# Causal masks added on TensorE, by identity-times-triangle matmuls, in place of VectorE and GpSimd masking

**Trace summary.** One profiled execution on the slowest core, in us unless ns is written; L12 is line 12 of the kernel. 1 busy time (PEld: TensorE's weight loads), 2 busy tenths in 40 slices (PEclk: granted clock), 3 DMA queues, 4 the chain that ended last, 5 costly groups with the idle time before them and its releaser, 6 DMA issues.

```text
span 1947.4 us, 39726 instructions
## 1 busy us (share of the span) xinstructions
PE 1786.4 (92%) x11407; PEld 947.6 (49%) x11407; DVE 1200.1 (62%) x4108; ACT 1039.2 (53%) x2143; POOL 562.3 (29%) x654
## 2 busy tenths in 40 slices
PE   4899999999879999997999999999989999996798
PEld 2233333333334444443677777777734444443476
DVE  4888888888378888884222222222288898883334
ACT  1366666666636666765333433334346666664332
POOL 5112232213144445532100000000335455522022
PEclk9899999999979999999999999999989999997799
DMA  3821223331133333330000000000333333320232
GB/s 90 197 51 35 63 52 66 66 66 33 35 66 67 68 66 66 67 67 2 1 1 1 0 0 0 0 0 0 65 67 67 67 66 78 72 51 1 77 104 58
DMA packets 74538, 97.40 MB, mean 50 GB/s; under 512 B 11296, under 2 KB 65023, under 8 KB 69759
## 3 DMA queue, kind: packets, MB, share of 16 engines
q1 hardware_dynamic: 73726, 93.39, 21.6%
q0 software_dynamic: 640, 2.10, 0.4%
HBM read 54.79 MB, written 39.85 MB: 49 GB/s over the span
## 4 chain that ended last, share of the span: by engine, by line
PE 79%; DVE 6%; issue 5%; DMA 4%; SPq 3%; ACT 2%; POOL 1%; DVEq 0%; ACTq 0%; POOLq 0%
PE bank L1557 14%; PE bank L1564 14%; PE bank L1449 14%; PE bank L1464 14%; PE bank L1438 11%; PE bank L1405 4%; PE bank L1354 2%; DVE row_max L1054 2%; DMA stacks<-shift 1%; SPq L392 1%; PE bank L1425 1%; ACT work L788 1%; PE bank L1383 1%; DMA k_parts_dram<-k_parts 1%; PE bank L1369 1%
## 5 line engine op out<-in xcount | busy, mean ns | idle before, releaser
L788 ACT ACTIVATE work<-bank 128x512 f32<-128x512 f32 (+3 forms) x1536 | 675.0, 492 | 406.7 <-PE bank L1449 391.8
L1438 PE MATMUL bank<-stacks 112*128 112x512 bf16 (+3 forms) x1536 | 496.5, 336 | 42.9 <-DVE row_max L1051 15.0
L1051 DVE CUSTOM_DVE_ANT_0 bank<-bank,mask_q 128x512 f32<-128x512 f32 (+3 forms) x1024 | 479.7, 510 | 86.8 <-PE bank L1438 73.8
L1449 PE MATMUL bank<-stacks 128*128 128x512 bf16 (+3 forms) x1536 | 491.7, 334 | 36.9 <-ACT work L788 21.0
L1054 DVE TENSOR_REDUCE row_max<-bank 128x1 f32<-128x512 f32 x512 | 326.5, 681 | 76.1 <-PE bank L1438 73.1
L1449 PEld LDWEIGHTS bank<-stacks 128*128 128x128 bf16 x1536 | 152.5, 102 | 401.5 <-ACT work L788 305.5
L1464 PE MATMUL bank<-work,Vt 128*32 128x512 f32 (+3 forms) x3072 | 329.2, 500 | 7.1 <-ACT av_sb L794 3.0
L903 ACT ACTIVATE work<-bank,cols 128x512 f32<-128x512 f32 x256 | 176.0, 687 | 286.6 <-PE bank L1557 282.8
L1564 PEld LDWEIGHTS bank<-w_sb,work 128*128 128x128 f32 x2560 | 296.1, 192 | 26.5 <-issue 25.4
L1564 PE MATMUL bank<-w_sb,work 128*128 128x128 f32 x2560 | 299.3, 275 | 0.0
L1224 DVE SCALAR_TENSOR_TENSOR yr<-bank,combine,yr 128x128 f32 (+1 forms) x256 | 72.1, 344 | 343.9 <-PE bank L1564 343.9
(11 more groups left out here) (186 smaller groups left out, 1386.7 us busy)
## 6 DMA issues: line engine op xcount, KB each, us to landing
stacks<-q_parts_dram SPq DMA_DIRECT2D x48, 384.0 KB, 6.0
stacks<-k_parts_dram SPq DMA_DIRECT2D x48, 384.0 KB, 5.5
q_parts_dram<-q_parts SPq DMA_DIRECT2D x48, 192.0 KB, 2.8
w_sb<-in_L_ffn_e_w_dram SPq DMA_DIRECT2D x32, 256.0 KB, 3.0
q_parts_dram<-q_parts SPq DMA_DIRECT2D x48, 128.0 KB, 2.8
stacks<-shift SPq DMA_DIRECT2D x384, 2.0 KB
k_parts_dram<-k_parts SPq DMA_DIRECT2D x32, 192.0 KB, 5.2
k_parts_dram<-k_parts SPq DMA_DIRECT2D x32, 128.0 KB, 4.7
```

The source lines that it names most:

```text
L788: act.activation(probs(ph, step)[:, n, :], bank_k(ph, u)[:, 0:w], ACT.Exp, scale=SCALE).then_inc(s["exp_done"], 1)
L1051: dve.tensor_tensor_reduce(bank_q(ph, v)[:, 0:w], bank_q(ph, v)[:, 0:w], mask_q[:, S - w:S], 1.0, NEG, ALU.add, ALU.max, row_max[:, at:at ...
L1438: pe.matmul(bank_q(ph, v)[:, 0:w], Qs[q][h % 2][0:SHIFT_ROW, h // 2, c * P:(c + 1) * P], Ks[q][0:SHIFT_ROW, h // 2, 0:w], start=True, stop ...
L1449: pe.matmul(bank_k(ph, u)[:, 0:S - lo], Ks[q][:, h // 2, c * P:(c + 1) * P], Qs[q][h % 2][:, h // 2, lo:S], start=True, stop=True).then_in ...
```

**Old kernel.**

| what | value |
|---|---|
| median of 3 runs | 1951.95 us (1948.44 to 1956.43) |
| profiled execution | 1947.4 us (its span) |
| TensorE matmul busy | 1786.4 us, 92% |
| VectorE busy | 1200.1 us, 62% |
| ScalarE busy | 1039.2 us, 53% |
| GpSimd busy | 562.3 us, 29% |

**Task.**

```python
att = jnp.einsum('bhqd,bhkd->bhqk', q, k) * hd ** (-0.5)
causal = jnp.tril(jnp.ones((T, T), bool))
att = jnp.where(causal, att, -jnp.inf)
att = jax.nn.softmax(att, axis=-1)
y = jnp.einsum('bhqk,bhkd->bhqd', att, v).transpose(0, 2, 1, 3).reshape(Bb, T, C)
return y @ wo + bo
```

**Change tried.** Two 128x128 bf16 triangles are built at the start, with -1e30 where a score is masked. In the causal layers each score matmul leaves its accumulation open, and a second matmul, identity times triangle over 128 columns, adds the mask into the diagonal block of the same bank. VectorE takes a plain maximum, GpSimd's select is gone, and weighing runs 9 steps behind the first pass in place of 10 (which also moves the head selection, the projection of v and the output projection by one step).

```diff
@@ -84,7 +84,8 @@
         ident = sb("ident", [P, P])
         identb = sb("identb", [P, P], BF16)
 
-        mask_q = sb("mask_q", [P, S])
+        mask_q = sb("mask_q", [P, P], BF16)
+        mask_k = sb("mask_k", [P, P], BF16)
         head_sel = sb("head_sel", [P, 36])
         ones8 = sb("ones8", [E, P])
         blockdiag = sb("blockdiag", [P, H])
@@ -248,7 +249,7 @@
                      "qf_ready", "q_copied", "kf_ready", "k_copied", "q_split_chain", "k_split_chain", "q_split",
                      "k_split", "q_spilled", "k_spilled", "q_stacked", "k_stacked", "v_ready", "scores_q", "max_done",
                      "shift_half", "shift_split", "max_T", "shift_copied", "shift_rows0", "shift_rows1", "scores_k",
-                     "exp_done", "masked", "av_done", "av_copied", "heads_sel", "recip_done", "y_ready", "yT_done",
+                     "exp_done", "av_done", "av_copied", "heads_sel", "recip_done", "y_ready", "yT_done",
                      "yT_copied", "out_proj", "bias_added", "residual_done", "mv_chain") + more
             return {n: sem(f"{tag}_{n}") for n in names}
 
@@ -322,7 +323,7 @@
 
         def weigh_lag(ph):
 
-            return LAG + 2 if ph.causal else LAG + 1
+            return LAG + 1
 
         def select_step(ph):
 
@@ -509,7 +510,7 @@
 
             link(pool.memset(tril_rows[:, :], 0.0))
             pool.memset(ones8[:, :], 1.0).then_inc(s_const, 1)
-            for t in (ident, identb, mask_q, head_sel, batch_row):
+            for t in (ident, identb, mask_q, mask_k, head_sel, batch_row):
                 link(pool.memset(t[:], 0.0))
             link(pool.memset(blockdiag[:, :], 1.0))
 
@@ -522,7 +523,8 @@
             select(blockdiag[:, :], [[HD, H]], ALU.is_ge, 0.0, HD - 1, -1)
             select(batch_row[:, :, :], [[-1, NB], [0, P]], ALU.not_equal, 1.0, 0, 1)
             select(identb[:, :], [[-1, P]], ALU.not_equal, 1.0, 0, 1)
-            select(mask_q[:, S - P:S], [[-1, P]], ALU.is_ge, NEG, 0, 1)
+            select(mask_q[:, :], [[-1, P]], ALU.is_ge, NEG, 0, 1)
+            select(mask_k[:, :], [[1, P]], ALU.is_ge, NEG, 0, -1)
             select(head_sel[:, 0:32].rearrange("p (j d) -> p j d", j=HG), [[-32, HG], [-1, HD]], ALU.not_equal, 1.0, 0, 1)
             select(head_sel[:, 32:36], [[-32, HG]], ALU.not_equal, 1.0, -HD, 1)
             link(pool.memset(minus_half[:, :], -0.5))
@@ -617,13 +619,6 @@
                 def split_k(b, piece):
                     split(piece, k_f, k_parts, s["kf_ready"], s["k_copied"], s["k_split_chain"], s["k_split"], b)
 
-                def mask(b, step):
-
-                    wait(pool, s["exp_done"], b * UNITS + (step + 1) * HG)
-                    block_ = probs(ph, step)[:, :, 0:P]
-                    pool.affine_select(out=block_, in_=block_, compare_op=ALU.is_ge, fill=0.0, base=0,
-                                       pattern=[[0, HG], [1, P]], channel_multiplier=-1).then_inc(s["masked"], 1)
-
                 def ready(piece, b, q):
                     what, n = piece
                     if what == "xn":
@@ -652,9 +647,6 @@
                     def body(i, q, prev, cur, nxt):
 
                         for k in range(STEPS):
-                            b, _, step, on = second_pass(i, q, prev, cur, k, LAG)
-                            if on and ph.causal:
-                                mask(b, step)
                             if k == 2 and cur:
                                 bias(i, q)
                             if 3 <= k < 6:
@@ -1045,14 +1037,8 @@
                     dve.wait_ge(s["scores_q"], i * UNITS + v + 1)
                     c = first_chunk(ph, k)
                     w, at = first_width(ph, c), HG * (k // TC * TC + c) + n
-                    if ph.causal:
-
-                        dve.sem_inc(s_own_dve, 1)
-                        dve.tensor_tensor_reduce(bank_q(ph, v)[:, 0:w], bank_q(ph, v)[:, 0:w], mask_q[:, S - w:S], 1.0, NEG,
-                                                 ALU.add, ALU.max, row_max[:, at:at + 1]).then_inc(s["max_done"], 1)
-                    else:
-                        dve.tensor_reduce(row_max[:, at:at + 1], bank_q(ph, v)[:, 0:w], AX_X, ALU.max)\
-                            .then_inc(s["max_done"], 1)
+                    dve.tensor_reduce(row_max[:, at:at + 1], bank_q(ph, v)[:, 0:w], AX_X, ALU.max)\
+                        .then_inc(s["max_done"], 1)
 
                 def split_max(b, g):
 
@@ -1435,8 +1421,11 @@
                         pe.wait_ge(s["q_stacked"], (i + 1) * (16 * STACK_DMAS))
                         pe.wait_ge(s["k_stacked"], (i + 1) * (16 * STACK_DMAS))
                     wait(pe, s["max_done"], i * UNITS + max(0, v + 1 - first_banks(ph)))
-                    pe.matmul(bank_q(ph, v)[:, 0:w], Qs[q][h % 2][0:SHIFT_ROW, h // 2, c * P:(c + 1) * P],
-                              Ks[q][0:SHIFT_ROW, h // 2, 0:w], start=True, stop=True).then_inc(s["scores_q"], 1)
+                    ins = pe.matmul(bank_q(ph, v)[:, 0:w], Qs[q][h % 2][0:SHIFT_ROW, h // 2, c * P:(c + 1) * P],
+                                    Ks[q][0:SHIFT_ROW, h // 2, 0:w], start=True, stop=not ph.causal)
+                    if ph.causal:
+                        ins = pe.matmul(bank_q(ph, v)[:, w - P:w], identb[:, :], mask_q[:, :], start=False, stop=True)
+                    ins.then_inc(s["scores_q"], 1)
 
                 def second(b, q, step, n):
 
@@ -1446,16 +1435,17 @@
                     if c == 0 and n == 0:
                         pe.wait_ge(rows_shifted(ph, g), (b * (G // 2) + g // 2 + 1) * (16 * SHIFT_DMAS))
                     wait(pe, s["exp_done"], b * UNITS + max(0, u + 1 - (5 - first_banks(ph))))
-                    pe.matmul(bank_k(ph, u)[:, 0:S - lo], Ks[q][:, h // 2, c * P:(c + 1) * P],
-                              Qs[q][h % 2][:, h // 2, lo:S], start=True, stop=True).then_inc(s["scores_k"], 1)
+                    ins = pe.matmul(bank_k(ph, u)[:, 0:S - lo], Ks[q][:, h // 2, c * P:(c + 1) * P],
+                                    Qs[q][h % 2][:, h // 2, lo:S], start=True, stop=not ph.causal)
+                    if ph.causal:
+                        ins = pe.matmul(bank_k(ph, u)[:, 0:P], identb[:, :], mask_k[:, :], start=False, stop=True)
+                    ins.then_inc(s["scores_k"], 1)
 
                 def weigh(b, q, step):
 
                     g, c = step // TC, step % TC
                     lo = second_low(ph, c)
                     pe.wait_ge(s["exp_done"], b * UNITS + (step + 1) * HG)
-                    if ph.causal:
-                        pe.wait_ge(s["masked"], b * STEPS + step + 1)
                     if step == 0:
                         pe.wait_ge(s["v_ready"], b + 1)
                     if c == 0:
```

**Effect.** Change in run time: +3.2%.

The changed kernel takes 2015.33 us (2010.8 to 2017.77, 4 runs) against 1950.55 us for the kernel before, measured beside it: ratio 1.0321, 95% interval 1.03 to 1.0343. It is 64.8 us slower.

The account below looks back on a forecast made before the run. No engine has much slack in the causal layers, TensorE least: +7.7 us, less 2.5 into gaps, less about 2.5 VectorE relief, is +2.7 per batch, times 16: 43 us on 1951.95, named as 1993 us, range 1945 to 2045.

Parts of the forecast that it names:

- What is added: Causal layers, TensorE: two 128-column mask matmuls for each of 64 units, 128 x 0.06 = 7.7 us more work per batch.
- What of it falls into gaps: TensorE's recorded idle time, 14.8 of 260 us, takes 2.5 us per batch of the new matmuls, perhaps more under shared latency.
- What relief VectorE gives: Cheaper maximum saves VectorE 1 to 5 us per batch, perhaps half on the path: about 2.5 us.
- The plain maximum's price: VectorE, 512 columns: masked maximum starts every 0.65 us, plain takes 0.63; estimated saving 0.02 to 0.08 us per unit.
- Sixteen periods at the full price: Two causal layers of eight batches make about 16 periods, each charged +2.7 us: 43 us in all.
- The strongest way to the other side: VectorE's back-to-back stretches set the period; masks fall into TensorE's waits, each batch loses 1.5 us: about 1928 us; faster 0.15.
- The shorter lag: Weighing one step behind moves a full-width weighing into the 384-column step, where TensorE is already filled; no size given.

**Why the prediction was right in direction and range, and where its sum was off.**

The forecast was 43 us slower, by 2.7 us a batch in 16 batches (its sum gives 1995 us; the 1993 that it names is a slip); it is 65 us slower, and a steady batch is 4.8 us longer (44.2 to 49.0 us). A batch has 64 first and 64 second score matmuls, each of which got a mask matmul; weighing is the product with V that follows them.

The main cause is TensorE's time for the 2048 new mask matmuls, in the causal layers where TensorE already was the engine that everything goes through in order. With both mask matmuls left out of the changed kernel and nothing else altered it takes 1943.2 us, against 2015.3 with them: they cost 72 us. When every mask matmul is issued twice it takes 2100.8 us, another 85.5.

- **What is added: 7.7 us a batch, from matmuls of 128 columns that start 0.06 us apart.** Right in kind and 0.7 us high. In the trace after, a stretch of two second and two first scores with a weighing in it grew by 0.22 us for its four masks, 0.055 each, which is 7.0 us a batch and 113 us in all. The Trainium skill ("TensorE: Matmul & The Clock Gate", section Back-to-back issue gap) puts a sustained stream of weight load and matmul at about 81 ns for 128 columns and the isolated gap at about 56 ns. By the first the masks would take 2048 x 0.081 = 166 us of TensorE, an estimate from that page; the trace here agrees with the second, 55 ns, although each mask matmul has a weight load of its own.
- **What of it falls into gaps: 2.5 us.** Right in size, partly by luck. Without masks a batch takes 44.1 us and with them 49.0, so 4.9 of 7.0 us are exposed and 2.1 hidden. But the forecast took the 2.5 from TensorE's recorded idle time, and that is not what was filled: it fell only from 88.22 - 83.97 = 4.25 us to 97.96 - 94.90 = 3.06 in two batches, 0.6 a batch. The rest went under latency that the records count as busy, which the forecast had named and not priced. Over a batch, the 8 stretches of four scores with nothing else in them grew by 0.04 to 0.12 us in place of 0.22, since they end waiting for the exponential that frees one of two PSUM banks; the 24 that hold a weighing or another product paid 4.46 of 5.28 us. That reserve is finite: the second set of masks exposed 5.8 us a batch.
- **What relief VectorE gives: 2.5 us.** This is the step that failed. The waits on the row maximum did vanish (5.1 to 0.2 us in two batches), and VectorE is busy 69.33 us in two batches in place of 77.56, 4.1 us a batch, within the 1 to 5 that were forecast; what was wrong is that half of it lies on the path. With the relief and the earlier weighing and no mask matmul at all, a batch takes 44.1 us as before, and the kernel gains 7 us in place of 40. In that kernel the weight-load queue waits 23.1 us in two batches for exponentials in place of 19.8, and 8.6 us in place of 3.8 ahead of the weighing. Since the earlier weighing cost 8 us where it was undone with the masks in place, the relief by itself may be worth up to about 15 us, an estimate; no run has it alone.
- **The plain maximum's price.** The forecast set 0.65 us from start to start for the masked maximum of 512 columns against 1.89 / 3 = 0.63 for the plain one. The 1.89 us run to the end of the third, whose end overlaps the next start; the starts are 0.60 us apart. The saving is 0.05 us, inside the 0.02 to 0.08 that the forecast allowed.
- **Sixteen periods at the full price.** Too many, and it offset part of the miss: 4.8 us in 16 batches would be 77 us. Between the profiled executions (61.7 us apart) the fourteen periods between projections of v add 50.8 us: twelve are longer by 4.75 us on average, and the first of each layer is shorter, 83.9 us in place of 87.5 and 43.7 in place of 46.3. The other 11 us come behind the last projection of v of each layer.
- **The strongest way to the other side, that VectorE's back-to-back stretches set the period (1928 us).** Against it stands the same run: with the plain maximum and no added work on TensorE the kernel takes 1943.2 us, a gain of 0.4%, and not the 1.5 us a batch that this rival wanted with the masks in place.
- **The shorter lag.** The forecast saw a cost in it and put no number on it: with weighing two steps behind the second scores again, the changed kernel takes 2007.1 us, 8 us less (48.5 us a batch in place of 49.0). That it comes from the full-width weighing in the 384-column step was not shown. That weighing waits for nothing new because of the lag stands: its waits on the exponential went from 0.6 to 2.7 us in two batches with the change, but they are 2.9 with the lag put back.
- **Halves.** With only the second pass masked on TensorE the kernel takes 1985.2 us, with only the first 1968.1, so both cost (35 and 18 us). They are not a clean comparison of the passes: the first of these kernels also has the shorter lag and no select on GpSimd and keeps VectorE's slower maximum, while the second has VectorE's plain maximum.

7.0 added, less 2.1 hidden, less 0.1 of relief net of the lag, is 4.8 us a batch, which is what the trace shows. Against the forecast's 2.7 that is 0.7 less added, 0.4 less hidden and 2.4 less relief. In 16 batches this would be some 34 us more than forecast; since not every period grew by this much, the forecast fell short by 22 us only.

**What to carry to other kernels.**

In this kernel, elementwise work moved onto TensorE was paid in the distance between matmul starts, and was nearly free only where a stretch of matmuls already ended in a wait; count those stretches in the timeline instead of taking the engine's mean idle share. Price the relief of the other engines by itself, with the work left out altogether and nothing else changed: if that kernel is hardly faster, buying this relief with TensorE's time cannot pay. TensorE goes through its waits one after the other, so removing one can lengthen the next, as the wait on the exponential here did. And compare two instructions both by their starts, or both by their durations, never one by each.

**What the runs showed of the hardware.**

An accumulating 128x128 bf16 matmul with its own weight load, between score matmuls, adds 0.055 us at a granted clock of 1.00, although each weight load is recorded with 0.10 us:

```profile
L1427 PEld LDWEIGHTS bank<-mask_q,identb 128*128 128x128 bf16 x1024 | 102.1, 100 | 2.0 <-issue 1.9
```

The plain maximum of 512 columns starts every 0.60 us back to back, in the outer layer of the kernel before and in the causal layer of the changed one alike, though each is recorded with 0.67 to 0.68 us; at 384 columns it is 0.47 us. Outer layer, before:

```profile
300.43 0.68 DVE L1054 TENSOR_REDUCE row_max<-bank 128x1 f32<-128x512 f32 x1
301.03 0.68 DVE L1054 TENSOR_REDUCE row_max<-bank 128x1 f32<-128x512 f32 x1
```

Causal layer, after:

```profile
726.78 0.67 DVE L1040 TENSOR_REDUCE row_max<-bank 128x1 f32<-128x512 f32 x1
727.37 0.67 DVE L1040 TENSOR_REDUCE row_max<-bank 128x1 f32<-128x512 f32 x1
727.97 0.54 DVE L1040 TENSOR_REDUCE row_max<-bank 128x1 f32<-128x384 f32 x1
728.44 0.54 DVE L1040 TENSOR_REDUCE row_max<-bank 128x1 f32<-128x384 f32 x1
```

The fused mask and maximum of 512 columns takes 0.65 us from start to start behind another of its kind, and 0.61 behind a copy (703.15 to 703.76 us in the trace before).
